# Second delta rule: strengths multiplied in ahead, decays summed behind the last level, the next pair's key products ahead of this pair's output

**Profile.** The page is one execution under the profiler, slowest core; times in us unless marked ns, Lnnn a source line. Parts: engine busy times, 40 slices in busy tenths (PEclk is TensorE's granted clock), DMA queues, the critical chain, the costliest instruction groups (busy, mean ns, idle before and its releaser), DMA issues. The chain is left out here.

```text
span 3340.9 us, 61822 instructions
## 1 busy us (share of the span) xinstructions
PE 3005.6 (90%) x19853; PEld 1784.6 (53%) x19900; DVE 2094.8 (63%) x4572; ACT 1513.2 (45%) x2411; POOL 1965.1 (59%) x1260
## 2 busy tenths in 40 slices
PE   4799999999999779998899999999999778888788
PEld 2355555555555667764444444444444357777456
DVE  4577777777777552126767776777675366666652
ACT  2466666666666313325344444444444231112633
POOL 4478778778778320004788888888888425433500
PEclk8799999999999789998999999999999888888789
DMA  6755555555553010001000000000000000000300
GB/s 169 178 174 185 195 175 184 193 177 183 193 179 111 3 42 9 0 15 41 20 30 20 29 20 29 20 29 20 29 20 10 8 1 0 0 0 1 79 1 13
DMA packets 147586, 232.46 MB, mean 70 GB/s; under 512 B 16548, under 2 KB 85228, under 8 KB 147501
## 3 DMA queue, kind: packets, MB, share of 16 engines
q1 hardware_dynamic: 147500, 231.36, 21.7%
HBM read 147.80 MB, written 83.52 MB: 69 GB/s over the span
## 5 line engine op out<-in xcount | busy, mean ns | idle before, releaser
L438 POOL TENSOR_TENSOR sb_a_acc<-sb_a_acc,sb_a_PT 128x1024 f32<-128x1024 f32 x252 | 596.7, 2368 | 38.0 <-ACT sb_a_PT L516 31.7
L599 DVE TENSOR_REDUCE sb_a_mx<-ps_a_A 128x1 f32<-128x512 f32 x768 | 506.3, 686 | 97.3 <-PE ps_a_A L759 92.2
L516 ACT ACTIVATE sb_a_PT<-ps_a_SC 128x1024 f32<-128x1024 f32 (+1 forms) x416 | 425.7, 1023 | 309.3 <-PE ps_a_SC L782 280.6
L1674 POOL TENSOR_TENSOR sb_a_acc<-sb_a_acc,sb_a_PT 128x512 f32<-128x512 f32 (+2 forms) x384 | 487.5, 1270 | 37.2 <-ACT sb_a_PT L1770 10.5
L1770 ACT ACTIVATE sb_a_PT<-ps_a_SC 128x1024 f32<-128x1024 f32 (+2 forms) x256 | 234.3, 916 | 564.3 <-PE ps_a_SC L2049 330.7
L2068 PE MATMUL ps_a_PV<-sb_a_PT,sb_a_XN 128*128 128x512 f32 (+2 forms) x896 | 435.6, 603 | 2.2 <-ACT sb_a_PT L1770 0.7
L1863 DVE TENSOR_REDUCE sb_a_mx<-ps_a_A 128x1 f32<-128x512 f32 x384 | 256.6, 679 | 280.3 <-PE ps_a_A L2024 240.1
L2049 PE MATMUL ps_a_SC<-sb_a_QX,sb_a_XT 128*128 128x512 f32 (+1 forms) x832 | 396.7, 596 | 0.1
L759 PE MATMUL ps_a_A<-sb_a_KS,sb_a_QS 97*128 97x512 bf16 x768 | 301.2, 393 | 24.1 <-DVE sb_a_QS L591 18.3
L782 PE MATMUL ps_a_SC<-sb_a_QS,sb_a_KS 105*128 105x128 bf16 (+1 forms) x3328 | 256.8, 220 | 13.4 <-DVE sb_a_QS L613 13.4
L793 PE MATMUL ps_a_PV<-sb_a_PT,sb_a_V 128*32 128x256 f32 (+1 forms) x3328 | 266.7, 392 | 0.4 <-issue 0.3
(11 more groups left out here) (530 smaller groups left out, 5902.3 us busy)
## 6 DMA issues: line engine op xcount, KB each, us to landing
sb_a_C<-in_ctx_dram SPq DMA_DIRECT2D x64, 768.0 KB
a_KD<-sb_a_K SPq DMA_DIRECT2D x192, 256.0 KB, 4.1
sb_a_KS<-a_KD SPq DMA_DIRECT2D x256, 192.0 KB
a_KD<-sb_a_K SPq DMA_DIRECT2D x192, 144.2 KB, 2.6
sb_a_KS<-a_KD SPq DMA_DIRECT2D x256, 108.2 KB
sb_a_QP<-a_QD SPq DMA_DIRECT2D x6, 384.0 KB, 16.4
sb_a_dn<-n_L_ffn_expert_down_dram SPq DMA_DIRECT2D x1, 2048.0 KB, 15.1
a_QD<-sb_a_PT SPq DMA_DIRECT2D x3, 512.0 KB, 3.0
```

Source lines behind the costliest of these rows:

```text
L438: pool.tensor_tensor(acc[:, :], first[:, :], PT[slot(a, j)][:, :], ALU.add).then_inc(s["acc"], 1)
L516: act.activation(PT[slot(a, j)][0:n, :], SC[(a + j) % 2][0:n, :], ACT.Exp).then_inc(s["exp"], 1)
L599: v.tensor_reduce(mx[:, p, c:c + 1], A[u % 2][:, :], AXX, ALU.max).then_inc(s["am"], 1)
L1674: pool.tensor_tensor(acc[a][0:m, :], first, PT[u % 4][0:m, HQ * i:HQ * i + HQ], ALU.add).then_inc(s["acc"], 1)
```

**Old kernel.**

| what | value |
|---|---|
| median of 3 runs | 3337.82 us (3337.78 to 3339.6) |
| the profiled execution, its time / its span | 3342.74 us / 3340.9 us |
| busy: TensorE, VectorE, ScalarE, GpSimd | 3005.6, 2094.8, 1513.2, 1965.1 us |
| mean granted TensorE clock, whole span | 0.947 |
| L1011 (one QL multiply for each of 16 tiles), first and last start | 2713.8 and 3039.4 us |
| L982 (level masks on GpSimd, output in LT): its engine idle before it | 240.8 us over 48 |
| L1031 (subtraction at a level's end): count, busy, idle before it | 80, 89.1 us, 113.4 us |

**Reference program.**

```python
def step(S, inp):
    qt, kt, vt, bt, gt = inp
    S = S * jnp.exp(gt)[..., None, None]
    u = bt[..., None] * (vt - jnp.einsum('bhk,bhkv->bhv', kt, S))
    S = S + jnp.einsum('bhk,bhv->bhkv', kt, u)
    ot = jnp.einsum('bhk,bhkv->bhv', qt, S)
    return (S, ot)
```

**Modification.** Strengths: the matrix SB = (strict upper mask) x (strength) is built one pair ahead, behind the first level, in space of `k.hT`, and the decays LT are multiplied by SB (`gates`) in place of the plain mask; the separate multiply of E by the strengths goes. Decays: they are spread into E (`spread`) behind the fourth level and no longer behind the fifth, and TensorE sums them right behind the fifth level's products and no longer behind the value products. The next pair's key products (`products`) stand ahead of this pair's output on TensorE. The copy of the output moves from VectorE to ScalarE. In `vector` the order of the masks, scores and subtractions changes. The first delta rule calls the same functions in their new form.

```diff
--- before.py
+++ after.py
@@ -890,7 +890,7 @@
 
 
 
-CORE_SEMS = ("lu", "cum", "lt", "ql", "gl", "gm", "qm", "e", "gq", "em", "emp", "p0", "xx", "x1", "t1", "t1s", "p", "u")
+CORE_SEMS = ("lu", "cum", "lt", "sb", "gl", "ql", "qm", "e", "gq", "em", "emp", "p0", "xx", "x1", "t1", "t1s", "p", "u")
 
 
 class Core:
@@ -914,6 +914,7 @@
         self.XX = two("XX", [P, 2, 4, P])
         self.T1s = two("T1s", [P, 4, P])
         self.mask = k.SU if same_mask else k.U
+        self.SB = [k.hT[:, 512 * a:512 * a + 512].rearrange("p (u t) -> p u t", t=P) for a in range(2)]
         self.T1 = [k.ps(f"{tag}_T1{a}", [P, 4, P], F32, ctx) for a in range(2)]
         self.W = [k.ps(f"{tag}_W{a}", [P, 4, P], F32, ctx) for a in range(2)]
         self.PP = [k.ps(f"{tag}_PP{a}", [P, 2, 4, P], F32, ctx) for a in range(2)]
@@ -960,6 +961,7 @@
             for a in range(2):
                 wait(pe, s["t1s"], self.at(i, a, l - 1, LEVELS - 1))
                 if l == 1:
+                    wait(pe, s["x1"], 2 * i + a + 1)
                     wait(pe, s["qm"], 2 * i + a + 1)
                 for u in range(4):
                     if l < LEVELS - 1:
@@ -986,37 +988,49 @@
 
         bc = lambda m: m[:, :].unsqueeze(1).to_broadcast([P, 4, P])
         for a in range(2):
+            wait(v, s["emp"], self.at(i - 1, a, LEVELS - 2, LEVELS - 1))
             v.tensor_tensor(self.E[a][:, :, :], bc(self.k.U), ld[a].unsqueeze(2).to_broadcast([P, 4, P]), ALU.mult).then_inc(s["lu"], 1)
 
-    def vector(self, v, s, i, beta):
+    def strengths(self, v, s, i, beta):
+
+        for a in range(2):
+            v.tensor_tensor(self.SB[a], self.k.SU[:, :].unsqueeze(1).to_broadcast([P, 4, P]), beta[a].unsqueeze(2).to_broadcast([P, 4, P]),
+                            ALU.mult).then_inc(s["sb"], 1)
+
+    def gates(self, v, s, i):
+
+        for a in range(2):
+            wait(v, s["lt"], 2 * i + a + 1)
+            wait(v, s["sb"], 2 * i + a + 1)
+            v.tensor_tensor(self.E[a][:, :, :], self.LT[a][:, :, :], self.SB[a], ALU.mult).then_inc(s["gl"], 1)
+
+    def vector(self, v, s, i, read):
 
         k = self.k
         bc = lambda m: m[:, :].unsqueeze(1).to_broadcast([P, 4, P])
         gs = [(a, 2 * i + a) for a in range(2)]
         for a, g in gs:
-            wait(v, s["lt"], g + 1)
-            v.tensor_tensor(self.E[a][:, :, :], self.LT[a][:, :, :], bc(k.SU), ALU.mult).then_inc(s["gl"], 1)
-        for a, g in gs:
             wait(v, s["gl"], g + 1)
             wait(v, s["gq"], g + 1)
-            v.tensor_tensor(self.E[a][:, :, :], self.PP[a][:, 0, :, :], self.E[a][:, :, :], ALU.mult).then_inc(s["gm"], 1)
-        for a, g in gs:
-            wait(v, s["gm"], g + 1)
-            v.tensor_tensor(self.E[a][:, :, :], self.E[a][:, :, :], beta[a].unsqueeze(2).to_broadcast([P, 4, P]), ALU.mult)\
-             .then_inc(s["e"], 1)
-        for a, g in gs:
+            v.tensor_tensor(self.E[a][:, :, :], self.PP[a][:, 0, :, :], self.E[a][:, :, :], ALU.mult).then_inc(s["e"], 1)
             wait(v, s["e"], g + 1)
             v.tensor_tensor(self.Em[a][0][:, :, :], self.E[a][:, :, :], bc(k.LV[0]), ALU.mult).then_inc(s["em"], 1)
         for a, g in gs:
+            wait(v, s[read], g - 1)
             v.tensor_tensor(self.QL[a][:, :, :], self.LT[a][:, :, :], bc(self.mask), ALU.mult).then_inc(s["ql"], 1)
+
+        def scores(a, g):
+            wait(v, s["ql"], g + 1)
+            v.tensor_tensor(self.QL[a][:, :, :], self.PP[a][:, 1, :, :], self.QL[a][:, :, :], ALU.mult).then_inc(s["qm"], 1)
+
+        scores(*gs[0])
+        for a, g in gs:
+            wait(v, s["p0"], g + 1)
+            v.tensor_tensor(self.XX[a][:, 0, :, :], bc(k.ident), self.PP[a][:, 0, :, :], ALU.subtract).then_inc(s["xx"], 1)
         for a, g in gs:
             wait(v, s["em"], g + 1)
             v.tensor_tensor(self.XX[a][:, 1, :, :], bc(k.ident), self.Em[a][0][:, :, :], ALU.subtract).then_inc(s["x1"], 1)
-            wait(v, s["p0"], g + 1)
-            v.tensor_tensor(self.XX[a][:, 0, :, :], bc(k.ident), self.PP[a][:, 0, :, :], ALU.subtract).then_inc(s["xx"], 1)
-        for a, g in gs:
-            wait(v, s["ql"], g + 1)
-            v.tensor_tensor(self.QL[a][:, :, :], self.PP[a][:, 1, :, :], self.QL[a][:, :, :], ALU.mult).then_inc(s["qm"], 1)
+        scores(*gs[1])
 
     def levels(self, v, s, i, lo=1, hi=LEVELS):
 
@@ -1216,6 +1230,7 @@
             v.tensor_scalar(ld[:, :], t3[:, :], alog[:, 0:1], -1.0, ALU.mult, ALU.mult).then_inc(s["g4"], 1)
             v.wait_ge(s["g4"], 3)
             v.wait_ge(s["n"]["turned"], NG)
+            v.wait_ge(s["v"], NG)
             with v.Fori(0, NG // 2) as i:
                 gs = [(a, 2 * i + a) for a in range(2)]
                 for a, g in gs:
@@ -1223,7 +1238,9 @@
                     v.tensor_copy(beg[a][:, :], beta[:, bass.ds(4 * g, 4)]).then_inc(s["lb"], 1)
                 wait(v, s["lb"], 4 * i + 4)
                 core.spread(v, s, i, [t[:, :] for t in ldg])
-                core.vector(v, s, i, [t[:, :] for t in beg])
+                core.strengths(v, s, i, [t[:, :] for t in beg])
+                core.gates(v, s, i)
+                core.vector(v, s, i, "oq")
                 core.levels(v, s, i)
                 for a, g in gs:
                     xs = k.x[:, bass.ds(4 * g, 4), :]
@@ -2178,7 +2195,7 @@
     kq, kqT = two("kq", [P, 2, P]), two("kqT", [P, 2, P])
     X4 = two("X4", [P, 2, H, P])
     vg, ug = two("vg", [P, H, DV]), two("ug", [P, H, DV])
-    ldg, beg = two("ldg", [P, H]), two("beg", [P, H])
+    ldg, beg, ben = two("ldg", [P, H]), two("beg", [P, H]), two("ben", [P, H])
     OA = ZPf[:, 0:NT * VD].rearrange("p (n c) -> p n c", c=VD)
     oT = [sb(f"oT{i}", [VD // 2, 4, P]) for i in range(2)]
     core = Core(k, "a4c", ctx, False)
@@ -2292,6 +2309,10 @@
                 core.copies(act, s, i, 3, LEVELS)
                 if more:
                     core.decays(act, s, i + 1)
+                for a in range(2):
+                    g = 2 * i + a
+                    wait(act, s["oo"], g + 1)
+                    act.activation(OA[:, bass.ds(g, 1), :].rearrange("p o (h c) -> p (o h) c", c=DV), core.W[a][:, :, 0:DV], ACT.Copy).then_inc(s["oc"], 1)
 
             front(0)
             core.decays(act, s, 0)
@@ -2377,34 +2398,45 @@
                         v.tensor_tensor(X4[a][:, w, :, :], kqT[a][:, w, :].unsqueeze(1).to_broadcast([P, H, P]),
                                         k.quad[:, :].unsqueeze(2).to_broadcast([P, H, P]), ALU.mult).then_inc(s["kx"], 1)
 
-            def spread(i):
+            def ahead(i):
 
                 for a in range(2):
                     v.tensor_copy(ldg[a][:, :], ld[:, bass.ds(2 * i + a, 1), :].rearrange("p o h -> p (o h)")).then_inc(s["ll"], 1)
-                wait(v, s["ll"], 2 * i + 2)
+                    v.tensor_copy(ben[a][:, :], beta[:, bass.ds(2 * i + a, 1), :].rearrange("p o h -> p (o h)")).then_inc(s["ll"], 1)
+                wait(v, s["ll"], 4 * i + 4)
+                core.strengths(v, s, i, [t[:, :] for t in ben])
+
+            def spread(i):
                 core.spread(v, s, i, [t[:, :] for t in ldg])
 
             def pair(i, more):
                 gs = [(a, 2 * i + a) for a in range(2)]
+                core.vector(v, s, i, "oo")
+                core.levels(v, s, i, 1, 2)
+                if more:
+                    ahead(i + 1)
+                core.levels(v, s, i, 2, 3)
+                if more:
+                    front(i + 1)
+                core.levels(v, s, i, 3, 4)
                 for a, g in gs:
                     v.tensor_copy(beg[a][:, :], beta[:, bass.ds(g, 1), :].rearrange("p o h -> p (o h)")).then_inc(s["lb"], 1)
-                wait(v, s["lb"], 2 * i + 2)
-                core.vector(v, s, i, [t[:, :] for t in beg])
-                core.levels(v, s, i, 1, 3)
-                if more:
-                    front(i + 1)
-                core.levels(v, s, i, 3, LEVELS)
+                core.levels(v, s, i, 4, 5)
                 if more:
                     spread(i + 1)
+                core.levels(v, s, i, 5, LEVELS)
+                if more:
+                    core.gates(v, s, i + 1)
+                wait(v, s["lb"], 2 * i + 2)
                 for a, g in gs:
                     wait(v, s["w4"], g + 1)
                     v.tensor_tensor(ug[a][:, :, :], core.W[a][:, :, 0:DV], beg[a][:, :].unsqueeze(2).to_broadcast([P, H, DV]), ALU.mult).then_inc(s["u"], 1)
-                for a, g in gs:
-                    wait(v, s["oo"], g + 1)
-                    v.tensor_copy(OA[:, bass.ds(g, 1), :].rearrange("p o (h c) -> p (o h) c", c=DV), core.W[a][:, :, 0:DV]).then_inc(s["oc"], 1)
-
+
+            v.wait_ge(s["xz"], 8)
+            ahead(0)
             spread(0)
             front(0)
+            core.gates(v, s, 0)
             with v.Fori(0, NT // 2 - 1) as i:
                 pair(i, True)
             pair(NT // 2 - 1, False)
@@ -2489,18 +2521,24 @@
```

(15 more changed lines are left out.)

**Forecast.** The chain over seven pair boundaries in the second delta rule was taken to bound the kernel. Gains of 37, 4 and 5 us against losses of 7 and 2 made 37 less: 3301 us, range 3284 to 3321.

**Effect.** The edit saved 1.5% of the run time.

The changed kernel takes 3287.36 us (median of 4 runs, 3286.5 to 3293.83) against 3337.97 us for the kernel before beside it. The ratio is 0.9848, with a 95% interval of 0.9836 to 0.986: 50.6 us less, by the interval 47 to 55.

The account below looks back on a forecast made before the run.

Parts of the forecast that it names:

- the boundary between two pairs sets the end: Second delta rule: the chain over the seven boundaries between pairs sets the end; gain 5.3 us per boundary, 37 in all.
- the key products start 2.7 us earlier because the decays are spread before the last level: Pair boundary, TensorE: sums run at once, value products follow, next key products start near 2890.9 instead of 2893.58, 2.7 us earlier.
- The wait for the decays on which the forecast rested: Pair boundary before the change: after the value products TensorE waits for decays that VectorE spreads only after its last level.
- key products to first level shrink by 2.6 us: Key products' end to first usable difference: 6.7 us becomes about 4.1, strength multiply and masks out, output in; gain 2.6.
- GpSimd's long passes take back 7 us by holding the early spread, and making the strengths ahead 2: Second delta rule: passes hold early spread and last level in two or three pairs, minus 7; strengths 0.3 a pair, minus 2.
- less idle time may raise the clock, 5 us: Second delta rule's loop: the granted clock is 0.89, and less idle time may raise it, plus 5 us.
- the first delta rule and the last pair give 4 us: Last pair and the first delta rule's two rounds shed the strength multiply of 1.28 us from their chain, plus 4.

**Why the prediction was right, and where its terms were off.**

The forecast was 3301 us, range 3284 to 3321. The kernel takes 3287.36 against 3337.97: 50.6 us less, where 37 were forecast.

The main cause of the gain is that TensorE gets from one pair of tiles to the next sooner. A period (key products to key products) took 45.2 to 47.8 us and now takes 39.3 to 40.6 (42.5 for the first), 43.2 us less over the seven: 17.4 from the key products to the first level, 11.1 in the first level, 14.7 behind it. Two parts of the change, each put back alone, carry much of this, and each also keeps the clock up. With this pair's output ahead of the next pair's key products again, the changed kernel takes 3314.6 us. With the multiply by the strengths behind the key products again it takes 3312.1 us. With the decays late again it takes 3289.8 us, no measurable loss. These losses overlap, since each contains the clock.

- **That the boundary between two pairs sets the end** held. The second delta rule went from 465.1 to 419.7 us, 45.5 of the 55.9 us between the profiled executions (50.6 between the medians).
- **That the key products start 2.7 us earlier because the decays are spread before the last level:** the size was near and the cause was wrong. From the end of the first level to the next key products a plain pair went from 29.5 to 27.5 us, 2.0 less. With early decays but the output ahead of the key products it stays at 29.4: TensorE makes the sums either way, and early sums only push the value products back by as much. The place of the output does it: 3.67 us from value to key products where the output stands between, 1.72 where it does not. The wait for the decays on which the forecast rested was read at one of only two boundaries that have it (1.15 us of idle time, behind copies that a GpSimd pass had held). At the other five the sums of the kernel before started within 0.2 us of the value products' end.
- **That key products to first level shrink by 2.6 us** came out in size, 10.39 to 7.66, 2.7 less, and that was luck. The forecast added up output, transposes, one score multiply and one subtraction, and took the mask passes to be gone from there. Three of the four still stand there, and VectorE sets this stretch: with the output away from it, it stays at 7.66 us. So the output is free there, and it fills TensorE's idle time besides. The strengths' multiply is 1.06 of the 2.73 us, by the run that put it back. The other 1.67 (11.5 of the 17.4 us over the seven periods) are by the trace the new order of VectorE's steps: a difference of 1.68 us now stands behind the one that TensorE waits for, and one mask is made earlier. No run put that order back.
- **That GpSimd's long passes take back 7 us by holding the early spread, and making the strengths ahead 2:** nearly all of it was too much. The hold is real: where the spread starts together with such a pass it takes 4.74 us and not 1.29. VectorE was about to wait for the level anyway, so a pair loses 1.06 us, and only two pairs do. The kernel before lost 1.35 us in the same two pairs, by its copies, so against before nothing is lost. The strengths cost nothing: from the first level's end to the value products the changed kernel takes 25.76 us, 1.65 more than before, for the sums that now stand there. With the strengths late this is the same, and with the decays late it is 24.10 us, as in the kernel before.
- **That less idle time may raise the clock, 5 us:** the right mechanism, sized too small. In the kernel before, TensorE idles 2.7 us behind the key products; its granted clock falls from 1.00 to 0.50 in each pair and is back at 1.00 only 7 to 10 us later, within the first level. With products of constants in its idle times, and nothing of the change, the kernel before kept a clock of 1.00 and took 3327.3 us where 3336.9 stood beside it; its seven periods lost 10.5 us. The changed kernel gets most of this: clock 1.00 in five of seven pairs.
- **The first level's own order** was not in the forecast. At a clock of 1.00 it takes 4.66 us in the old order of VectorE's steps and 4.20 in the new, because the two differences that TensorE waits for now come one behind the other. That is 3 us over seven pairs. Together with the clock, the first level gave 11.1 us.
- **That the first delta rule and the last pair give 4 us** came out near: the first delta rule fell by 2.8 us, from 129.8 to 127.0, and what the second fell by outside the seven periods is 45.5 - 43.2 = 2.3. The 2.8 is uncertain, since the same code for the first delta rule took 123.9 and 127.1 us in two other runs (the old code 130.1 in one).

Summed, the boundary gave 32 us in place of 37 (17.4 ahead of the first level, 14.7 behind it), the holds and strengths took nothing in place of 9, the first level gave 11 in place of 5, and the ends gave 5 in place of 4: 48 us, beside 50.6 measured. So the forecast lay as near as it did because misses went against each other: the boundary gave 5 us less than forecast, while 9 us of losses did not come and the first level gave 6 us more. The remaining 2 to 3 us are not traced to a place; single executions differ by more in stages that did not change.

The Trainium skill, "SBUF — State Buffer", section "SBUF: two separate sides", states that VectorE and GpSimd share a pair of ports, and that the one whose instruction has it blocks the other's until its end; of VectorE's instructions it names those in a two-port mode and those with two inputs in SBUF. In the kernel before the trace agrees: copies of 128x4 elements take 1.66 us (0.23 in other pairs) and end at 2889.25, the pass at 2889.22. In the changed kernel the spread is held too, but ends at 2856.76 while GpSimd's pass, by its rough span, runs to 2857.94. In two other pairs the spread starts 0.8 us before the end of such a pass and is not held at all (1.29 us). There page and trace differ, and the measurement stands.

Open is how the parts would do alone in the kernel before. VectorE's new order and the move of the output's copy to ScalarE were not put back alone; in VectorE's program order the copy would stand ahead of the next pair's steps, so the early key products probably need the move.

**What to carry to other kernels.**

Where two iterations of a dependent chain meet, issue on the bottleneck engine first what the next iteration waits for, and put work that nobody waits for (here the output) into the time in which that engine would idle. An idle gap costs twice where it brings TensorE's clock down: here 2.7 us of waiting were followed by 7 to 10 us at half clock. Before an early start of some input is counted as a gain, check that its consumer on the same engine does not merely change places with other work that must be done anyway. And read a wait at several iterations before counting it for all: here two boundaries of seven had it.

**What the runs showed of the hardware that was not expected.**

- Products whose result nobody reads, put into 2.7 and 2.1 us of idle time in each pair, made the kernel before 9.6 us faster (3327.3 against 3336.9).
- A short gap can bring the clock down, and not each time. In the changed kernel each pair of the steady loop has the same idle time of 1.4 us ahead of its first level; in one the clock fell to 0.50 for some 3.5 us and the level took 5.50 us in place of 4.20, in its neighbours it stayed at 1.00.
